# Cross-attention kernel: the self-attention mask goes into PSUM by an identity matmul, and the first two contexts are loaded and measured ahead of the self-attention

## The chip, the cores and the metric

The kernel runs on one core of one Trainium2 chip. The metric is device time in microseconds (us), lower is better. A core has TensorE (PE), VectorE (DVE), ScalarE (ACT), GpSimd (POOL) and SyncE (SP), each with an instruction queue of its own that runs in order; here DMAs are issued by SP, some of the first by ACT.

## The reference, cut to what matters

Two attention layers over 32 batches, 56 tokens (T) of 128 channels (C), 16 heads (H) of 8 channels, and a context of 1500 rows (J).

```python
# layer 0: self-attention with a causal and a padding mask
x = layernorm(tgt, ln1); q, k, v = heads(x @ sa_wqkv)
wei = einsum('bhtd,bhsd->bhts', q, k) * scale
wei = where(causal, wei, -inf); wei = where(tgt_padding_mask[:, None, None, :], -inf, wei)
result = tgt + merge(softmax(wei) @ v) @ sa_wproj + sa_bproj
# layer 0: cross-attention on the context, and a feed-forward path
xq, xs = layernorm(result, ln2), layernorm(src, ln2)
result += merge(softmax(heads(xq @ ed_wq) @ heads(k2).T * scale) @ v2) @ ed_wproj + ed_bproj
result += relu(layernorm(tgt, ln3) @ ff_w1 + ff_b1) @ ff_w2 + ff_b2
# layer 1: cross-attention on the same context without a layer norm of it, residual, layer norm
```

`src` is the same context in both layers; only layer 0 normalises its rows (mean and variance over 128 channels).

## The kernel before

The program is a row of stages with a barrier of all engines between them: `setup` (parameters, constants), `projections_and_ff`, `self_attention`, then for each layer `cross_attention` and `after_cross`. Within a stage each engine runs its own list of steps, written out by hand, and semaphores order them; the middle steps are a hardware loop of two steps.

`self_attention` works on 16 pairs of batches (item j, buffer u = j mod 2). Its step p touches several items at once:

- POOL, `gpsimd_step`: `divide(p+1)` (L522), `block_keys(p+3)` (L514, two instructions), `extend_residual(p-1)` (L528), `reciprocal_deviation(p-1)` (L534, a power), `low_queries(p-2)` (L539).
- DVE, `vector_step`: `normalise(p-2)` (L547, waits for POOL's power), `denominators(p+1)` (L552 the sum, L555 the reciprocal that POOL's divide waits for), `residual_and_statistics(p-1)`, `mask_and_shift(p+2)`: two additions of the mask `bias` to the scores in PSUM (L562), the maximum over SBUF (L566), the subtraction of the maximum over SBUF (L569).
- ACT: copies between PSUM and SBUF, and the exponential of `p+1` (L600), which waits for L569.
- PE, `tensor_step`: `turn_probabilities(p)` (L648), `project_out(p-1)` (L657), `transpose_xhat(p-2)` (L664, waits for L547), `score(p+2)` (L636), `project_queries(p-2)`, `weigh_values(p)` (L673).

The mask table `bias` for all items (`[128, NP, T]`) is made once by one DVE instruction (L741) in a block of its own ahead of the steps.

`cross_attention` works on 32 items (one batch each). In layer 0 its start is a chain: SP loads contexts 0 and 1 (L837) and copies the queries (L857, 12 DMAs for each item); DVE takes statistics of context 0 (L913, L920, L922), POOL the power -1/2 (L884), DVE the statistics of context 1 and then the normalised context 0 (`normalise_first`, L891, twelve instructions); PE transposes it (L1018), projects keys, and scores all keys for the maxima (L1051, DVE L938); the first real scores are L1075. POOL meanwhile sets constants (L880), blocks queries (L865), expands queries (L875, after their copies) and normalises context 1 (L899, L904); SP copies the split keys (L847) before the first L1075. From there each item takes one pipelined step.

## Time and profile before

| | |
|---|---|
| median of 3 runs (lowest to highest) | 1864.5 us (1864.39 to 1865.25) |
| the profiled execution: its time, its span | 1865.56 us, 1863.8 us |
| busy in the span: PE, PEld, DVE, ACT, POOL | 90%, 72%, 72%, 62%, 34% |
| stages on the span's clock (us) | setup 0 to 17, projections 19 to 74, self-attention 77 to 235, cross-attention of layer 0 from 237 |

PE is TensorE's matmuls, PEld its weight loads, which overlap PE. Line numbers (L569) are those of the kernel before. A timeline line gives start, duration, engine, line, operation, output and inputs, how often it repeats (x2: the duration is that of all), and in brackets how long the engine had been idle before it and who released it. "SPq" is SP's issuing of DMAs. The granted clock of TensorE (PEclk) is 1.00 at 2.4 GHz and 0.50 at 1.2 GHz.

### The profile page before, as it was taken

Reading aid. Unit: us, or ns where it says so; the run is one execution under the profiler, and the core shown is the slowest. Engines: PE = TensorE matmul, PEld = TensorE weight load, DVE = VectorE, ACT = ScalarE, POOL = GpSimd, SP = SyncE. Lnnn points to the kernel's source line nnn. Section 1 sums busy time; section 2 is a strip of 40 time slices with the busy share of each in tenths; the row PEclk is TensorE's granted clock in tenths of the full one; section 3 lists DMA queues with packets and bytes.
Section 4 is the critical chain, followed back from the end, with each engine's and each line's share of the span. In section 5 each row is a group of like instructions: output and inputs, shape, how many; then the busy total and the mean of one; then the engine's idle time right before and its main releaser. Section 6 shows DMA issues by size and latency. Waiting matters only on the chain. (4 is left out here: it accounts for less than half of the span.)

```text
span 1863.8 us, 57150 instructions
## 1 busy us (share of the span) xinstructions
PE 1674.4 (90%) x20836; PEld 1348.3 (72%) x20836; DVE 1344.9 (72%) x3027; ACT 1150.4 (62%) x1501; POOL 638.8 (34%) x577
## 2 busy tenths in 40 slices
PE   5677739999999999999998579999999999999994
PEld 4544427888888888888886458888888888888874
DVE  3478658888888888888873357777777777777755
ACT  2255535666666666666665546666666666666662
POOL 1278644444445555544440211111111111111103
PEclk9889969999999999999998889999999999999998
DMA  3000036665555555555651166666666666666630
GB/s 58 1 1 0 1 92 145 141 136 136 136 136 136 138 138 138 137 138 139 140 112 44 39 133 138 138 138 138 138 138 140 140 140 140 139 137 139 136 71 21
DMA packets 92241, 206.97 MB, mean 111 GB/s; under 512 B 53532, under 2 KB 59452, under 8 KB 92156
## 3 DMA queue, kind: packets, MB, share of 16 engines
q1 hardware_dynamic: 90188, 204.85, 49.6%
q10 hardware_dynamic: 1968, 0.96, 0.3%
q8 instruction: 56, 0.92, 0.2%
q14 instruction: 29, 0.24, 0.1%
HBM read 51.83 MB, written 0.92 MB: 28 GB/s over the span
## 5 line engine op out<-in xcount | busy, mean ns | idle before, releaser
L938 DVE TENSOR_REDUCE c_part_max<-ps 128x1 f32<-128x500 f32 x1344 | 827.6, 670 | 239.4 <-PE ps L1051 229.8
L971 ACT ACTIVATE c_probs<-ps 125x896 f32<-125x896 f32 x768 | 700.3, 916 | 220.5 <-PE ps L1075 141.9
L1075 PEld LDWEIGHTS ps<-c_q_op,c_k_op 103*125 103x125 f32 x3072 | 428.4, 189 | 154.2 <-issue 66.7
L1051 PE MATMUL ps<-c_k_hi,c_q_blk 128*128 128x500 f32 x1344 | 502.0, 443 | 5.0 <-DVE c_k_lo L929 2.8
L1075 PE MATMUL ps<-c_q_op,c_k_op 103*125 103x224 f32 x3072 | 479.0, 285 | 30.2 <-issue 13.5
L875 POOL TENSOR_TENSOR c_q_op<-c_q_parts,quad_mask 96x224 fp32r<-96x224 f32 x256 | 136.0, 560 | 875.4 <-DMA c_q_parts<-oT_all 671.3
L1091 PE MATMUL ps<-c_probs,c_v_op 125*32 125x168 f32 (+1 forms) x12288 | 324.0, 262 | 0.0
L1091 PEld LDWEIGHTS ps<-c_probs,c_v_op 125*32 125x32 f32 x12288 | 284.6, 111 | 43.1 <-ACT c_probs L971 15.1
L1051 PEld LDWEIGHTS ps<-c_k_hi,c_q_blk 128*128 128x128 f32 x1344 | 225.7, 190 | 79.0 <-DVE c_part_max L938 53.5
L1032 PE MATMUL ps<-c_ctxT,wk 128*128 128x500 f32 x384 | 197.3, 599 | 0.5 <-ACT c_ctxT L978 0.5
L1063 PE MATMUL ps<-wv,c_ctxT 128*125 128x128 f32 x1536 | 193.8, 276 | 0.0
L1063 PEld LDWEIGHTS ps<-wv,c_ctxT 128*125 128x125 f32 x1536 | 182.7, 188 | 10.4
L978 ACT ACTIVATE c_ctxT<-ps 128x1000 f32<-128x1000 f32 x64 | 64.4, 1006 | 174.8 <-PE ps L1018 174.8
L1001 ACT ACTIVATE c_v_op<-ps 125x1024 f32<-125x1024 f32 (+1 forms) x128 | 104.2, 816 | 100.6 <-PE ps L1063 100.6
L929 DVE SCALAR_TENSOR_TENSOR c_k_lo<-ps,cols,c_k_hi 128x500 fp32r<-128x500 f32 x96 | 70.8, 738 | 61.7 <-ACT c_k_hi L987 60.1
L865 POOL TENSOR_TENSOR c_q_blk<-q_hi,head_mask 128x896 fp32r<-128x896 f32 x64 | 108.0, 1688 | 14.0 <-PE ps L1051 14.0
L884 POOL TENSOR_TENSOR c_rstd<-c_ve,minus_half 125x12 f32<-125x12 f32 x32 | 72.6, 2268 | 83.8 <-DVE c_ve L922 83.8
L913 DVE BATCH_NORM_STATS2 c_stats<-c_raw 125x6 f32<-125x128 f32 x384 | 82.2, 278 | 14.8 <-DMA c_raw<-in_ctx_dram 14.7
L904 POOL TENSOR_TENSOR c_xhat<-c_xhat,c_rstd 125x1536 f32<-125x1536 f32 x31 | 85.4, 2754 | 2.4
L953 DVE TENSOR_TENSOR c_q_op<-ps,ident 7x896 fp32r<-7x896 f32 x64 | 69.4, 1084 | 22.7 <-PE ps L1057 20.7
L899 POOL TENSOR_TENSOR c_xhat<-c_raw,c_mv 125x1536 f32<-125x1536 f32 x31 | 85.6, 2762 | 0.0
L987 ACT ACTIVATE c_k_hi<-ps,cols 128x500 fp32r<-128x500 f32 x96 | 65.3, 681 | 20.6 <-DMA c_k_op<-c_k_hi 18.0
(139 smaller groups left out, 1394.5 us busy)
## 6 DMA issues: line engine op xcount, KB each, us to landing
c_k_op<-c_k_hi SPq DMA_DIRECT2D x512, 187.5 KB, 5.5
c_raw<-in_ctx_dram SPq DMA_DIRECT2D x64, 750.0 KB
c_k_op<-c_k_lo SPq DMA_DIRECT2D x256, 187.5 KB, 5.6
c_q_parts<-q_hi SPq DMA_DIRECT2D x512, 7.0 KB, 4.0
c_q_parts<-oT_all SPq DMA_DIRECT2D x256, 7.0 KB, 2.8
x_all<-in_x_dram SPq DMA_DIRECT2D x1, 896.0 KB
out_dram<-p_yb SPq DMA_DIRECT2D x8, 112.0 KB, 1.8
w<-in_L_xattn_ff_w_dram ACTq DMA_DIRECT2D x1, 256.0 KB
```

Source lines behind the costliest of these rows:

```text
L865: nc.gpsimd.tensor_tensor(q_blk[u][:, :, :], qT.unsqueeze(1).to_broadcast([C, H, T]), s["head_mask"][:, :].unsqueeze(2).to_broadcast([C, H ...
L875: nc.gpsimd.tensor_tensor(q_op[u][0:96, g, :, :], parts.unsqueeze(1).to_broadcast([96, GH, T]), s["quad_mask"][0:96, :].unsqueeze(2).to_br ...
L899: nc.gpsimd.tensor_tensor(xhat[u][:, :, :], raw[u][:, :, :], mv[:, :, 0:1].to_broadcast([JP, NT, C]), ALU.subtract).then_inc(m["centred"], 1)
L904: nc.gpsimd.tensor_tensor(xhat[u][:, :, :], xhat[u][:, :, :], rstd[:, :].unsqueeze(2).to_broadcast([JP, NT, C]), ALU.mult).then_inc(m["nor ...
L938: nc.vector.tensor_reduce(part_max[:, i // 3, i % 3:i % 3 + 1], ps[:, 4 + i % 3, 0:JB], AX.X, ALU.max).then_inc(m["max_done"], 1)
L971: nc.scalar.activation(probs[(NT * u + n) % NB][:, :].rearrange("p (a n) -> p a n", a=2), ps[0:JP, 2 * k:2 * k + 2, 0:2 * GT], ACT.Exp).th ...
L1001: nc.scalar.activation(v_op[u][:, 8 * part:8 * part + tiles, 0:H * VH].rearrange("p n (h e) -> p n h e", e=VH)[:, :, :, 0:D], ps[0:JP, 2 * ...
L1032: nc.tensor.matmul(ps[:, 4 + a, 0:JB], wk[:, :], ctxT[:, JB * a:JB * a + JB], start=True, stop=True).then_inc(m["k_projected"], 1)
L1051: nc.tensor.matmul(ps[:, 4 + a, 0:JB], rows, k_hi[:, JB * a:JB * a + JB], start=True, stop=True).then_inc(m["max_scored"], 1)
L1063: mm = nc.tensor.matmul(ps[0:JP, 2 * k + n // 4 - 2 * part, C * (n % 4):C * (n % 4) + C], ctxT[:, JP * n:JP * n + JP], wv[:, :], start=Tru ...
L1075: mm = nc.tensor.matmul(ps[0:JP, 2 * k + g // 2, GT * (g % 2):GT * (g % 2) + GT], k_op[u][:, g, JP * n:JP * n + JP], q_op[u][:, g, :, :].r ...
L1091: mm = nc.tensor.matmul(ps[32 * g:32 * g + 32, 7, c0:c1], v_op[u][:, n, GH * VH * g + v0:GH * VH * g + v0 + 32], probs[(NT * u + n) % NB][ ...
```

## The change

The mask of an item is made one step ahead in a small buffer (`stage_bias`), put into PSUM by two matmuls of an identity in fp32r with the mask as moving operand, and the scores are accumulated onto it. DVE takes the maximum from PSUM and subtracts it from PSUM (`shift`), so that the two additions are gone; `score` now waits for `shifted` of the item before, and not for `masked`. The buffers and semaphores of the cross-attention of layer 0 for raw contexts, statistics, variances and reciprocal deviations are set up ahead of everything; SP loads contexts 0 and 1 in `setup`, and DVE and POOL take their statistics and powers in the first steps of the self-attention. The mean/variance and reciprocal-deviation buffers become double.

```diff
 # setup, SP, behind the DMAs of the mask
+                for u in range(2):
+                    load_context(nc, sp, ctx, c0["raw"][u], u, c0["m"][f"loaded{u}"])
                 sp.wait_ge(m["mask_loaded"], 32)
...
+def context_statistics(nc, dve, raw, stats, q, u, tiles, m):
+    if tiles[0] == 0:
+        dve.wait_ge(m[f"loaded{u}"], 8 * (q - u) + 16)
+    for n in tiles:
+        nc.vector.bn_stats(stats[:, n, :], raw[:, n, :]).then_inc(m["stat"], 1)
+def context_variances(nc, dve, stats, mv, ve, q, m):
+    if not (isinstance(q, int) and q == 0):
+        dve.wait_ge(m["rstd_done"], q)
+    if not (isinstance(q, int) and q < 2):
+        dve.wait_ge(m["normed"], q - 1)
+    wait_alone(dve, m["gates"], m["stat"], NT * (q + 1))
+    for n in range(NT):
+        nc.vector.bn_aggr(mv[:, n, :], stats[:, n, :]).then_inc(m["aggr"], 1)
+    dve.wait_ge(m["aggr"], NT * (q + 1))
+    nc.vector.tensor_scalar(ve[:, :], mv[:, :, 1], EPS, None, ALU.add).then_inc(m["ve_done"], 1)
+def context_deviation(nc, pool, s, ve, rstd, q, m):
+    if not (isinstance(q, int) and q < 2):
+        pool.wait_ge(m["normed"], q - 1)
+    pool.wait_ge(m["ve_done"], q + 1)
+    nc.gpsimd.tensor_tensor(rstd[:, :], ve[:, :], s["minus_half"][0:JP, :], ALU.pow
+                            ).then_inc(m["rstd_done"], 1)
...
 # self_attention
-    def mask_and_shift(dve, j, u):
+    def stage_bias(dve, j, u):
+        dve.wait_ge(*m.done("scored", j - 2))
+        nc.vector.scalar_tensor_tensor(out=bias[u][:, :].unsqueeze(1), in0=s["pad"][:, bass.ds(j, 1), :],
+                                       scalar=MASKED, in1=s["causal"][:, :].unsqueeze(1),
+                                       op0=ALU.mult, op1=ALU.add).then_inc(m["bias_staged"], 1)
+    def shift(dve, j, u):
         dve.wait_ge(*m.done("scored", j))
-        dve.wait_ge(*m.done("exped", j - 2))
-        for half in range(2):
-            hs = slice(8 * half, 8 * half + 8)
-            nc.vector.tensor_tensor(scores[u][:, hs, :], ps[:, 4 + half, 0:8 * T].rearrange("p (h t) -> p h t", t=T),
-                                    bias[:, bass.ds(j, 1), :].to_broadcast([128, 8, T]), ALU.add
-                                    ).then_inc(m["masked"], 1)
-        dve.wait_ge(*m.done("masked", j))
-        nc.vector.tensor_reduce(negmax[u][:, :], scores[u][:, :, :], AX.X, ALU.max, negate=True
+        masked = ps[:, 4:6, 0:8 * T].rearrange("p a (h t) -> p a h t", t=T)
+        nc.vector.tensor_reduce(negmax[u][:, :].rearrange("p (a h) -> p a h", a=2), masked, AX.X, ALU.max, negate=True
                                 ).then_inc(m["maximum"], 1)
         dve.wait_ge(*m.done("maximum", j))
-        nc.vector.tensor_tensor(scores[u][:, :, :], scores[u][:, :, :],
-                                negmax[u][:, :].unsqueeze(2).to_broadcast([128, H, T]), ALU.add
-                                ).then_inc(m["shifted"], 1)
+        dve.wait_ge(*m.done("exped", j - 2))
+        nc.vector.tensor_tensor(scores[u][:, :, :].rearrange("p (a h) t -> p a h t", a=2), masked,
+                                negmax[u][:, :].rearrange("p (a h) -> p a h", a=2).unsqueeze(3).to_broadcast(
+                                    [128, 2, 8, T]), ALU.add).then_inc(m["shifted"], 1)
...
 # score, PE
-        wait_alone(pe, m["pe_gates"], *m.done("masked", j - 1))
+        pe.wait_ge(*m.done("bias_staged", j))
+        wait_alone(pe, m["pe_gates"], *m.done("shifted", j - 1))
+        for half in range(2):
+            nc.tensor.matmul(ps[:, 4 + half, 0:8 * T], ident_r[:, :],
+                             bias[u][:, :].unsqueeze(1).to_broadcast([128, 8, T]),
+                             start=True, stop=False, skip_group_check=True)
...
 # gpsimd_step
         if has(3):
             block_keys(pool, p + 3, 1 - u)
+        if isinstance(p, int) and p == -2:
+            for q in range(2):
+                context_deviation(nc, pool, s, c0["ve"], c0["rstd"][q], q, c0["m"])
...
 # vector_step
+        if has(3):
+            stage_bias(dve, p + 3, 1 - u)
+        if isinstance(p, int) and p == -3:
+            for q in range(2):
+                context_statistics(nc, dve, c0["raw"][q], c0["stats"][q], q, q, range(NT), c0["m"])
+                context_variances(nc, dve, c0["stats"][q], c0["mv"][q], c0["ve"], q, c0["m"])
         if has(-2):
             normalise(dve, p - 2, u)
...
         if has(2):
-            mask_and_shift(dve, p + 2, u)
+            shift(dve, p + 2, u)
...
 # the block ahead of the steps, DVE
-            nc.vector.scalar_tensor_tensor(out=bias[:, :, :], in0=s["pad"][:, :, :], scalar=MASKED,
-                                           in1=s["causal"][:, :].unsqueeze(1).to_broadcast([128, NP, T]),
-                                           op0=ALU.mult, op1=ALU.add).then_inc(m["prepared"], 1)
+            nc.vector.tensor_copy(ident_r[:, :], s["ident"][:, :]).then_inc(m["prepared"], 1)
...
 # cross_attention, start: SP, POOL, DVE
-            load(sp, 0, 0)
-            load(sp, 1, 1)
+            if layer == 1:
+                load(sp, 0, 0)
+                load(sp, 1, 1)
...
-            if layer == 0:
-                reciprocal_deviation(pool, 0)
...
             if layer == 0:
-                row_statistics(dve, 0, 0, range(NT))
-                variances(dve, 0, 0, True)
-                row_statistics(dve, 1, 1, range(NT))
                 normalise_first(dve)
-                variances(dve, 1, 1, False)
```

## Rows read from the trace of the kernel before

**Rows 1.** Windows, self-attention steady stretch: us, busy per engine, clock, DMA share, GB/s.

```profile
140.00:205.00 65.00, 48.22 (x386) 28.51 (x387) 54.41 (x87) 37.09 (x82) 53.20 (x47) 1.00 0.00 0
```

**Rows 2.** Timeline, one step of the self-attention, POOL and DVE, and POOL's later divide.

```profile
144.00 3.33 POOL L514 TENSOR_TENSOR a_kblk<-a_kT,head_mask 128x896 f32<-128x896 f32 x2
...
145.82 2.46 DVE L569 TENSOR_TENSOR a_scores<-a_scores,a_negmax 128x896 f32<-128x896 f32 x1
...
147.30 1.30 POOL L528 TENSOR_TENSOR resid<-resid,a_r 112x128 f32 x1
...
149.23 0.35 DVE L547 TENSOR_SCALAR a_xhat<-a_r,a_mv,a_rstd 112x128 f32<-112x128 f32 x1 [0.94 <-POOL a_rstd L534]
...
151.02 1.69 POOL L522 TENSOR_TENSOR a_probs<-a_probs,a_rden 128x896 f32<-128x896 f32 x1 [1.53 <-DVE a_rden L555]
...
194.08 1.69 POOL L522 TENSOR_TENSOR a_probs<-a_probs,a_rden 128x896 f32<-128x896 f32 x1 [1.44 <-DVE a_rden L555]
```

**Rows 3.** Waits, 140 to 205 us: waiter, releaser, us in total, times, longest.

```profile
PE ps L664 <- DVE a_xhat L547: 10.7, 8, 1.4
```

**Rows 4.** Durations by line, whole stage: ns min/median/max, first and last start.

```profile
L562 DVE TENSOR_TENSOR a_scores<-ps,a_bias x32: 561/615/626, 85.5 to 212.6; 128x448 f32<-128x448 f32 x32
L569 DVE TENSOR_TENSOR a_scores<-a_scores,a_negmax x16: 1092/2426/2466, 87.8 to 214.4; 128x896 f32<-128x896 f32 x16
...
L528 POOL TENSOR_TENSOR resid<-resid,a_r x16: 449/1298/1303, 113.6 to 230.6; 112x128 f32 x10, 112x128 f32<-112x128 f32 x6
```

**Rows 5.** Timeline, fp32r matmuls back to back in the cross-attention.

```profile
272.44 0.93 PE L1051 MATMUL ps<-c_k_hi,c_q_blk 128*128 128x500 f32 x3
```

**Rows 6.** Timeline, the start of the self-attention.

```profile
77.39 1.03 DVE L741 SCALAR_TENSOR_TENSOR a_bias<-pad,causal 128x896 f32<-128x896 uint8 x1
...
78.72 6.62 POOL L514 TENSOR_TENSOR a_kblk<-a_kT,head_mask 128x896 f32<-128x896 f32 x4 [17.90 <-SPq L745]
...
87.79 1.09 DVE L569 TENSOR_TENSOR a_scores<-a_scores,a_negmax 128x896 f32<-128x896 f32 x1
...
91.35 1.69 POOL L522 TENSOR_TENSOR a_probs<-a_probs,a_rden 128x896 f32<-128x896 f32 x1 [6.02 <-DVE a_rden L555]
```

**Rows 7.** Timeline, the start of the cross-attention of layer 0.

```profile
236.79 1.78 POOL L880 MEMSET c_v_op<- 125x2016 f32 x1 [1.67 <-POOLq L113]
...
238.53 1.69 POOL L865 TENSOR_TENSOR c_q_blk<-q_hi,head_mask 128x896 fp32r<-128x896 f32 x1
242.61 2.49 SPq L857 DMA_DIRECT2D c_q_parts<-oT_all  x4
245.08 2.42 DVE L913 BATCH_NORM_STATS2 c_stats<-c_raw 125x6 f32<-125x128 f32 x12 [12.56 <-DMA c_raw<-in_ctx_dram]
...
248.84 2.28 POOL L884 TENSOR_TENSOR c_rstd<-c_ve,minus_half 125x12 f32<-125x12 f32 x1 [8.62 <-DVE c_ve L922]
...
253.26 8.13 DVE L891 TENSOR_SCALAR c_xhat<-c_raw,c_mv,c_rstd 125x128 f32<-125x128 f32 x12
...
261.45 2.76 PE L1018 MATMUL ps<-ident,c_xhat 125*128 125x125 f32 x12 [27.46 <-DVE c_xhat L891]
...
265.00 2.76 POOL L899 TENSOR_TENSOR c_xhat<-c_raw,c_mv 125x1536 f32<-125x1536 f32 x1
...
276.00 2.82 SPq L847 DMA_DIRECT2D c_k_op<-c_k_hi  x4
...
276.94 1.02 PE L1018 MATMUL ps<-ident,c_xhat 125*128 125x125 f32 x8
...
285.50 0.79 PE L1075 MATMUL ps<-c_q_op,c_k_op 103*125 103x224 f32 x4
```

**Rows 8.** Durations of the twelve instructions of L891: ns min/median/max.

```profile
L891 DVE TENSOR_SCALAR c_xhat<-c_raw,c_mv,c_rstd x12: 328/336/2800, 253.3 to 261.1; 125x128 f32<-125x128 f32 x12
```

**Rows 9.** DMA issues of the page: KB each, median us from issue to landing.

```profile
c_k_op<-c_k_hi SPq DMA_DIRECT2D x512, 187.5 KB, 5.5
...
c_q_parts<-oT_all SPq DMA_DIRECT2D x256, 7.0 KB, 2.8
```

More of the change, by code:

```diff
@@ L100, in build @@
-        for layer in (0, 1):
-            with ExitStack() as own:
-                cross_attention(nc, s, own, ps, ctx, layer)
-            with ExitStack() as own:
-                after_cross(nc, s, own, ps, layer, out)
+        with ExitStack() as first:
+            c0 = {"m": first.enter_context(semaphores(nc, "c0_", CROSS_NAMES)),
+                  "raw": [first.enter_context(nc.sbuf_tensor(f"c0_raw{u}", [JP, NT, C], F32)) for u in range(2)],
+                  "stats": [first.enter_context(nc.sbuf_tensor(f"c0_stats{u}", [JP, NT, 6], F32)) for u in range(2)],
+                  "mv": [first.enter_context(nc.sbuf_tensor(f"c0_mv{u}", [JP, NT, 2], F32)) for u in range(2)],
+                  "ve": first.enter_context(nc.sbuf_tensor("c0_ve", [JP, NT], F32)),
+                  "rstd": [first.enter_context(nc.sbuf_tensor(f"c0_rstd{u}", [JP, NT], F32)) for u in range(2)]}
+            with ExitStack() as own:
+                before_cross(nc, s, own, ps, x, ctx, mask, w, c0)
+            with ExitStack() as own:
+                cross_attention(nc, s, own, ps, ctx, 0, c0)
@@ new lines, in build, with before_cross @@
+        with ExitStack() as own:
+            after_cross(nc, s, own, ps, 0, out)
+        with ExitStack() as own:
+            cross_attention(nc, s, own, ps, ctx, 1, None)
+        with ExitStack() as own:
+            after_cross(nc, s, own, ps, 1, out)
+def before_cross(nc, s, own, ps, x, ctx, mask, w, c0):
+    for name, shape in (("wqkv", [C, 3 * C]), ("wproj", [C, C]), ("wproj_heads", [C, GH, C]), ("w1", [C, FF]), ("w2", [C, 4, C]),
+                        ("ed_wkv", [C, 2 * C]), ("b1_cols", [C, 4]), ("causal", [128, T]),
+                        ("causal_low", [128, T]), ("wq0", [C, C]), ("x_all", [PT, NP, C])):
+        s[name] = own.enter_context(nc.sbuf_tensor(name, shape, F32))
+    s["pad"] = own.enter_context(nc.sbuf_tensor("pad", [128, NP, T], U8))
+    setup(nc, s, own, ps, x, ctx, mask, w, c0)
+    with ExitStack() as inner:
+        inputs = {name: inner.enter_context(nc.sbuf_tensor(name, shape, F32)) for name, shape in (
+            ("a_qT", [C, TOK]), ("a_kT", [C, B, T]), ("a_v", [T, B, C]), ("a_x_b", [PT, NP, C]))}
+        with ExitStack() as own:
+            projections_and_ff(nc, s, own, ps, inputs)
+        with ExitStack() as own:
+            self_attention(nc, s, own, ps, inputs, c0)
@@ L476, in run_steps, with self_attention @@
         step(eng, i, i % 2, lambda k, i=i: 0 <= i + k < count)
-def self_attention(nc, s, own, ps, inputs):
+def self_attention(nc, s, own, ps, inputs, c0):
     def two(name, shape):
         return [own.enter_context(nc.sbuf_tensor(f"a_{name}{u}", shape, F32)) for u in range(2)]
-    bias = own.enter_context(nc.sbuf_tensor("a_bias", [128, NP, T], F32))
+    ident_r = own.enter_context(nc.sbuf_tensor("a_ident_r", [128, 128], F32R))
+    bias = [own.enter_context(nc.sbuf_tensor(f"a_bias{u}", [128, T], F32R)) for u in range(2)]
     q_pair, v_pair, kblk = two("q_pair", [C, 2, 64]), two("v_pair", [T, 2, C]), two("kblk", [C, 2, H, T])
@@ L500, in self_attention @@
     TH = H // TJ
-    per = {"k_blocked": 2, "q_staged": 1, "v_staged": 1, "scored": 1, "masked": 2, "maximum": 1, "shifted": 1,
+    per = {"k_blocked": 2, "q_staged": 1, "v_staged": 1, "bias_staged": 1, "scored": 1, "maximum": 1, "shifted": 1,
            "exped": 1, "denom_done": 1, "rden_done": 1, "p_turned": TJ, "p_read": TJ, "divided": 1, "weighed": 1,
@@ L1194, in vector_step @@
         if ahead and layer == 0:
-            variances(dve, b + 2, u, False)
+            variances(dve, b + 2, u)
         maxima(range(1, 12))
```

75 lines of the change are left out of this document (25 added, 50 removed).

## The prediction

> **What bounds the kernel now.** I read the windows first, to split the span into stages. The change touches only the seams ahead of the long cross-attention loop of layer 0; that loop, and all of layer 1, keep their instructions. So I read two stretches in the timeline: the self-attention's step, and the start of the first cross-attention.
>
> In the steady self-attention a step lasts 8.61 us: the divides at 151.02 and 194.08 are five steps apart [rows 2]. No engine is full; PE runs at granted clock 1.00, its 2.4 GHz level, and is busy 48.2 of 65 us [rows 1]. What closes is a circle of POOL and DVE. POOL blocks keys for 3.33 us, extends the residual, takes a power; for that DVE waits 0.94 us ahead of normalise (L547); DVE then sums and takes the reciprocal; for that POOL waits 1.53 us ahead of the next divide [rows 2]. Whatever lengthens one POOL instruction in this circle lengthens the step. One is lengthened: the residual (L528) takes 1.30 us in the median and 0.45 at best [rows 4]. It starts as the key blocking ends and is done only 0.32 us after L569, the subtraction of the maximum, which itself takes 2.43 us in the median and 1.09 at best, having begun in the middle of the key blocking [rows 2, 4]. The two engines hold each other up: DVE waits for POOL's instruction, then POOL for DVE's. The additions of the mask, which read one operand from PSUM, never show this: 561 to 626 ns in 32 cases [rows 4]. PE waits on the same circle, 10.7 us in 8 steps, for L547 [rows 3].
>
> At the start of the cross-attention PE has nothing for 27.46 us: DVE waits 12.56 us (stage change included) until context 0 has landed, then statistics, a power, the statistics of context 1, and twelve normalising instructions in 8.13 us; only at 261.45, 24.66 us after the stage's start, do the transposes begin [rows 7]. The first real scores come 24.05 us later, at 285.50 [rows 7].
>
> **The change, part by part.**
>
> *The step of the self-attention.* The new subtraction reads the scores from PSUM and one operand from SBUF, the form of L562, so I take it as not held up by POOL: 1.1 to 1.25 us (two L562 are 1.23, the free L569 1.09) [rows 4]. The maximum stays near 1.1. DVE loses two L562 and half of L569, but DVE's own time is not the circle; what counts is that L528 falls from 1.30 to 0.45: -0.85 a step. If the PSUM form were held up after all, this term is 0; if nothing else comes, -0.85 is its other end.
>
> `stage_bias` is new: two SBUF operands, 56 columns; from L562 and the free L569 the slope is 1.06 ns a column and the fixed part 0.14 us, so 0.2 us (estimate) [rows 4]. It follows directly on the subtraction, which now ends while POOL still blocks keys. The trace has no such instruction beside POOL (L741 ran alone). Nearest is L569, also with two SBUF operands, which waits for POOL's instruction and then holds the next one: so +0.2 on L528, in the circle. The other end is 0. I take 0.2. The Trainium skill, "SBUF — State Buffer", section "Who interferes with whom", says that a VectorE instruction with two SBUF inputs contends with a GpSimd one that reads SBUF, and one with a single SBUF input does not. By that the subtraction goes free and `stage_bias` is what the change brings back: 7.96 us a step; without its second half 7.76.
>
> PE gets two matmuls of 448 columns in fp32r. Three such matmuls of 500 columns take 0.93 us including the drain of the last, of the order of 0.2 us each in a row [rows 5]; so 0.4 to 0.45 for two, their weight loads for the most part behind the work ahead. PE's own circle is 8.61 less the 1.34 that it waits for L547 [rows 3] = 7.27, plus 0.43 = 7.70. That stays under the 7.96 of POOL and DVE, so it is hidden by the wait for L547; without that cover it would be the whole 0.43. `score` now waits for `shifted` of the item before: in the loop that lies ahead of L547, for which PE waits anyway. It waits for `bias_staged` too, one step old by then. Behind both stand the query projection and the weighing of values.
>
> So 8.61 - 0.85 + 0.2 = 7.96, and over the 12 steps between items 2 and 14 that is -7.8 us (ends: -10.2, +2.4). In the last two items ACT's copies and PE set the pace; I count nothing.
>
> *The first steps of the self-attention.* The block ahead loses L741 (1.03) and gains a copy of 128 columns (estimate 0.28 by the slope above): -0.75 [rows 4, 6]. Then DVE has to take both contexts' statistics before it may shift item 0, and the variances of context 1 wait for the power of context 0, which stands on POOL behind four key blockings. Before, the subtraction of item 0 ended 10.16 us after those began (87.79 + 1.09 - 78.72) [rows 6]. Now: 6.62 of key blocking, 2.28 the power, 1.34 from the end of statistics to the next power (aggregates and variance, 247.50 to 248.84), 0.2 bias, 1.1 maximum, 1.15 subtraction = 12.7 [rows 6, 7]. With one more bias ahead of the sum this is +2.7 on the first divide (91.35 before) and from there on all that follows (ends: +1.5, if POOL's freer second item makes some good; +3.5). The wait of the second `score` for `shifted` lies beside the exponential, sum and divide of item 0.
>
> *The loads in setup.* Two issues more on SP, in front of a wait for the mask that SP has anyway; in its queue they stand behind the mask. I count 0, at most +1 for a later mask. The projections use no DMA, and a load of this size landed 8.3 us after its stage began (245.08) [rows 7], so the data are there long before 78 us; if not, DVE's first step would wait.
>
> *The start of the cross-attention.* Loads, statistics and both powers are gone from it. DVE can begin L891 at once. POOL's memset and key mask run until 240.22, 3.43 us after the start [rows 7]. L891 was held up by POOL (336 ns in the median, 2800 at most) [rows 8]. With one or two of the twelve through by then and the rest at 0.34: 6.5 us (ends: 4.0 unheld, 8.1 as before). So the transposes start at 6.55 and not at 24.66: -18.1.
>
> What could be late next? POOL's context 1: query copies issued by about 7.6 and landed by 10.5 (2.8 to land), expansion about 1.8 (four quarters of L865), memset 1.78, L865 1.69, two of 2.76: ready at 21.3 [rows 7, 9]. PE asks for it 15.5 us after its first transposes (276.94), at 22.0. And SP: 24 query copies take 15.2, then a load, then three times 2.82 for the keys: 24.0, landed at 29.5; PE asks at 30.6 [rows 7, 9]. Both just fit; I take 18.0 (ends: 13 if one is some 5 us late, 20.6).
>
> *Inside the loop of layer 0* the changed waits are looser than the old ones, on doubled buffers: 0.
>
> **Sum.** -18.0 - 7.8 + 2.7 - 0.75 = -23.9. The profiled execution took 1865.56 (span 1863.8 and 1.8 around it), which gives 1841.7. It lies 1.1 above the median of the runs; against that, 1840.6. I say 1841.
>
> **The rivals.**
>
> A, as above: 1841, within 1837 to 1845; chance 0.62.
>
> B, the subtraction from PSUM is still held up by POOL: the loop gives nothing and pays the bias, 18.0 + 0.75 - 2.7 - 2.4 = 13.7, so 1851. For it: L569's wait does not itself say which operand causes it. Against: 32 undisturbed L562. 0.08.
>
> C, a queue at the cross-attention's start becomes late: POOL's context 1 or SP's key copies, with margins of 0.7 and 1.1 us. Up to 5 us lost: 1841 to 1846. 0.18.
>
> D, better: no hold-up by `stage_bias`, L891 unheld, a shorter start: -20.6 - 10.2 + 1.5 - 0.75 = -30, so 1835. 0.08.
>
> E, the other side: PE's clock falls to its lower level in the self-attention. PE's matmuls are busy 6.4 us a step at 1.00 [rows 1]; at half the clock a step would come to 7.7 + 6.4 = 14.1 or somewhat less, 12 x 5.5 = 66 us lost, against 16 won elsewhere: about 1914. It decides from a step of about 10.3 us (16 won plus 3.7, over 12 steps, on 8.61). Against it: the clock holds 1.00 now with waits of 1.3 us in every step [rows 1, 3], and the change fills PE more. The Trainium skill, "TensorE: Matmul & The Clock Gate", section "HAM oscillation — how this bites in real kernels", says that TensorE is throttled again where it idles between bursts; by that rule E would need longer idling than now. 0.04.
>
> **How the numbers follow.** 0.2% (3.7 us) is about what a measurement of this kernel can tell from no change. A to D are all faster by more than that, E is slower. Faster 0.95, same 0.01, slower 0.04. The range 1834 to 1849 takes in A, C and D and leaves out B and E, 0.12 by these chances; I make it no narrower because the margins in C are of the size of my errors.
>
> **What would show it.** In the profile after: L528's successor near 0.45 to 0.65 us and the new subtraction near 1.2 in the loop; divides 7.8 to 8.0 us apart; `stage_bias` stretched to over 0.5 us in the steps in which it waits for POOL; the first divide some 15.3 us after the first key blocking; the first transposes of the cross-attention about 6.5 us after the stage's start, and its first real scores about 30.6. Wrong would be: steps that stay at 8.6 (B), PE waiting for context 1 or the copied keys (C), a granted clock of 0.50 in the steps (E).

## The result, and the profile after

The changed kernel takes 1855.12 us in the median of 6 runs (1850.21 to 1857.18), the kernel before 1864.29 us in the same session (1861.44 to 1865.25): ratio 0.9948, 95% interval 0.9932 to 0.9963. That is 9.2 us faster, and I had predicted 23 us with a range that ended at 1849. The direction was right, the size was not, and the range missed it.

The profiled execution has a span of 1852.4 us (before: 1863.8), so 11.4 us less. Where the span goes can be followed from seam to seam, with forecast and measurement side by side:

| stretch | before | after | change | forecast |
|---|---|---|---|---|
| until the steps of the self-attention begin | 78.72 | 77.95 | -0.77 | -0.75 |
| from there to the first divide | 12.63 | 15.01 | +2.38 | +2.7 |
| first to last divide (16 items) | 127.59 | 121.24 | -6.35 | -7.8 |
| last divide to the start S of the cross-attention | 17.85 | 17.68 | -0.17 | 0 |
| S to the first real scores | 48.71 | 42.10 | -6.61 | -18.0 |
| first real scores to the second join of the maxima | 20.58 | 22.85 | +2.27 | 0 |
| from there to the end of the span | 1557.72 | 1555.57 | -2.15 | 0 |

The second join of the maxima is the place from which the steps of the long loop of layer 0 begin to be alike, 306.08 us before and 296.83 after: -9.25. Of the last row, 2.2 us lie in that loop's 30 equal steps (687.05 us before, 684.83 after); in the runs below, whose loop is the same, they take 684.8 to 690.7 us, so I count the difference as no effect. One term is far off: the start of the cross-attention. The first row and the fourth scatter: in profiles whose instructions there are the same, the steps begin between 77.7 and 79.3 us, and 16.7 to 17.9 us lie between the last divide and S.

The first steps of the self-attention, timeline of the changed kernel (start, duration, engine, line; in brackets what the engine waited for), to be read against [rows 6]:

```profile
77.48 0.16 DVE L812 CAST a_ident_r<-ident 128x128 fp32r<-128x128 f32 x1
...
77.95 6.62 POOL L569 TENSOR_TENSOR a_kblk<-a_kT,head_mask 128x896 f32<-128x896 f32 x4 [17.04 <-SPq L814]
...
88.32 2.27 POOL L180 TENSOR_TENSOR c_rstd<-c_ve,minus_half 125x12 f32<-125x12 f32 x1 [1.36 <-DVE c_ve L173]
...
89.39 1.09 DVE L626 TENSOR_TENSOR a_scores<-ps,a_negmax 128x896 f32<-128x896 f32 x1
...
92.96 1.69 POOL L577 TENSOR_TENSOR a_probs<-a_probs,a_rden 128x896 f32<-128x896 f32 x1 [2.37 <-DVE a_rden L610]
```

The contexts' statistics stand ahead of the first subtraction, and POOL's second power waits for them: the first divide comes 15.0 us after the first key blocking (15.3 worked out). In the loop the three instructions that should show the mask's half, by line (ns min, median and max):

```profile
L626 DVE TENSOR_TENSOR a_scores<-ps,a_negmax x11: 1091/1091/1092, 110.1 to 192.3; 128x896 f32<-128x896 f32 x11
...
L583 POOL TENSOR_TENSOR resid<-resid,a_r x11: 448/453/458, 113.1 to 195.2; 112x128 f32 x10, 112x128 f32<-112x128 f32 x1
...
L615 DVE SCALAR_TENSOR_TENSOR a_bias<-pad,causal x11: 206/295/1686, 111.1 to 193.3; 128x56 fp32r<-128x56 f32 x10, 128x56 fp32r<-128x56 uint8 x1
```

The subtraction from PSUM is never held up (1.09 us, against 2.43 in the median of [rows 4]), the residual falls to 0.45, and the hold-up moves to `stage_bias` (up to 1.69). One step of the loop, timeline:

```profile
151.32 1.09 DVE L626 TENSOR_TENSOR a_scores<-ps,a_negmax 128x896 f32<-128x896 f32 x1
...
151.49 1.06 PE L710 MATMUL ps<-ident,a_probs 128*56 128x128 f32 x8
...
153.38 1.08 PE L710 MATMUL ps<-ident,a_probs 128*56 128x128 f32 x8 [0.83 <-ACT a_probsT L663]
...
154.01 1.07 ACT L663 ACTIVATE a_probsT<-ps 56x512 f32<-56x512 f32 x2 [0.30 <-PE ps L710]
...
154.99 0.94 ACT L657 ACTIVATE a_probs<-a_scores 128x896 f32<-128x896 f32 x1
...
155.71 0.64 PE L693 MATMUL ps<-a_bias,a_ident_r 128*128 128x448 f32 x2
...
155.96 1.09 DVE L607 TENSOR_REDUCE a_denom<-a_probs 128x16 f32<-128x896 f32 x1 [0.61 <-ACT a_probs L657]
156.27 1.72 PE L698 MATMUL ps<-a_kblk,a_q_pair 128*64 128x448 f32 x8
...
157.41 1.69 POOL L577 TENSOR_TENSOR a_probs<-a_probs,a_rden 128x896 f32<-128x896 f32 x1 [2.15 <-DVE a_rden L610]
```

What ends last here is not POOL's instruction but ScalarE: its exponential for the next item (L657) stands behind the four reads of the turned probabilities (L663), though the subtraction it needs was done at 152.41. DVE's sum waits 0.61 us for it and POOL's divide 2.15 us for the sum. Such a step lasts up to 8.65 us and the next 7.83; the two kinds draw together towards the end. Over items 2 to 14 the mean is 8.16 (8.62 before).

The start of the cross-attention, timeline (SPq: SP issuing transfers), against [rows 7]:

```profile
237.79 2.76 PE L1067 MATMUL ps<-ident,c_xhat 125*128 125x125 f32 x12 [8.57 <-DVE c_xhat L947]
...
247.50 0.47 SPq L153 DMA_DIRECT2D c_raw<-in_ctx_dram  x1
248.09 2.43 SPq L908 DMA_DIRECT2D c_k_op<-c_k_hi  x4
...
253.53 2.82 SPq L908 DMA_DIRECT2D c_k_op<-c_k_hi  x4
...
256.40 0.47 SPq L153 DMA_DIRECT2D c_raw<-in_ctx_dram  x1
259.20 0.17 DVE L994 TENSOR_REDUCE c_negmax<-c_part_max 128x7 f32<-128x21 f32 x1
...
273.98 1.25 ACT L1036 ACTIVATE c_k_hi<-ps,kv_bias 128x500 fp32r<-128x500 f32 x2 [18.48 <-DMA c_k_op<-c_k_hi]
273.98 1.15 PE L1124 MATMUL ps<-c_q_op,c_k_op 103*125 103x224 f32 x4 [10.95 <-issue]
```

S is 231.88. The transposes start at S+5.9 (forecast 6.55), the maxima are joined at S+27.3, the last key copy is issued by S+24.5 (forecast 24.0). All of that came as forecast. But PE then has no work for 11 us: the copied keys, for which ScalarE waits too, land just ahead of 273.98, S+42, 17.6 us after the last issue and not 5.5 [rows 9]. The windows of this stretch (behind the length the busy us of PE, PEld, DVE, ACT and POOL; the last three columns are the granted clock of TensorE, the busy share of the 16 DMA engines, and GB/s):

```profile
255.00:260.00 5.00, 3.14 (x8) 1.34 (x8) 4.60 (x10) 0.49 (x1) 1.69 (x1) 0.97 1.05 180
260.00:265.00 5.00, 3.04 (x4) 0.67 (x2) 1.85 (x7) 0.00 (x0) 0.00 (x0) 0.69 0.59 111
265.00:270.00 5.00, 0.00 (x0) 0.00 (x0) 1.39 (x8) 0.00 (x0) 0.00 (x0) 0.65 0.31 79
270.00:275.00 5.00, 1.02 (x5) 1.05 (x6) 0.24 (x1) 1.02 (x2) 0.00 (x0) 0.50 0.31 94
```

Until about 262 all 16 DMA engines are busy; from then until the keys are there the share is 0.31, which is 5 of 16. So a few engines still work while eleven stand idle, and the granted clock falls to 0.50 (1.2 GHz) as PE idles. Directly ahead of the key copies SP issues the load of context 2, 750 KB (247.50); in the kernel before, that load came 9 us ahead of them.

### The profile page after: what moved, and what is told of

Same layout as the page of the kernel before. It is cut to its first block and busy times, and to the rows that moved or that the text cites. A ratio compares the mean times of both kernels' runs of the same rounds, so it can differ in the third digit from the quotient of the medians.

```text
span 1852.4 us, 57224 instructions
## 1 busy us (share of the span) xinstructions
PE 1687.1 (91%) x20868; PEld 1354.9 (73%) x20868; DVE 1320.8 (71%) x3011; ACT 1149.7 (62%) x1501; POOL 628.7 (34%) x577
## 5 line engine op out<-in xcount | busy, mean ns | idle before, releaser
L1002 DVE TENSOR_TENSOR c_q_op<-ps,ident 7x896 fp32r<-7x896 f32 x64 | 69.3, 1083 | 21.0 <-PE ps L1106 17.6
L978 DVE SCALAR_TENSOR_TENSOR c_k_lo<-ps,kv_bias,c_k_hi 128x500 fp32r<-128x500 f32 x96 | 67.6, 730 | 17.8 <-ACT c_k_hi L1036 16.5
```

The source lines that it names most:

```text
L978: nc.vector.scalar_tensor_tensor(out=k_lo[:, JB * a:JB * a + JB], in0=ps[:, 4 + a, 0:JB], scalar=k_bias, in1=k_hi[:, JB * a:JB * a + JB].b ...
```

## The experiments

My theory after the comparison: (1) the load of context 2 delays the key copies behind it; (2) in the self-attention the place of the exponential closes a circle. Rivals: the copies are slow by themselves or because of the load behind them; the bias matmuls or the staged bias set the step. A reference for all runs is this table; times are from each run's trace, ratios are against runs of the kernel before on the same chip. That kernel's medians lay between 1864.29 and 1870.64 us in these sessions, so kernels of different sessions are compared by ratio.

| kernel | S | first real scores | second join | step, items 2 to 14 | ratio [95%] |
|---|---|---|---|---|---|
| before | 236.79 | 285.50 | 306.08 | 8.62 | 1 |
| changed | 231.88 | 273.98 | 296.83 | 8.16 | 0.9948 [0.9932, 0.9963] |
| keys_first | 232.18 | 262.38 | 290.07 | 8.16 | 0.9888 [0.9862, 0.9915] |
| load2_early | 232.67 | 262.89 | 283.51 | 8.15 | 0.9856 [0.9831, 0.9882] |
| load3_late | 231.43 | 274.06 | 294.70 | 8.15 | 0.9933 [0.9907, 0.9958] |
| load_split | 233.06 | 265.73 | 287.51 | 8.15 | 0.9827 [0.9808, 0.9847] |
| mask_alone | 228.27 | 276.96 | 296.92 | 8.16 | 0.9941 [0.9918, 0.9964] |
| contexts_alone | 237.28 | 279.38 | 300.23 | 8.62 | 0.9967 [0.9954, 0.9981] |
| bias_table | 231.89 | 274.27 | 296.98 | 8.22 | 0.9942 [0.9923, 0.9960] |
| no_bias_mm | 229.41 | 271.81 | 292.47 | 7.90 | one run |
| exp_first | 236.77 | 279.97 | 302.58 | 8.69 | 0.9974 [0.9958, 0.9991] |
| exp_between | 221.20 | 263.75 | 286.65 | 7.78 | one run |
| project_between | 240.16 | 282.22 | 302.87 | 8.74 | one run |
| all_three | 220.86 | 251.07 | 271.60 | 7.77 | 0.9820 [0.9800, 0.9840] |
| two_edits | 222.60 | 252.80 | 273.43 | 7.77 | 0.9829 [0.9801, 0.9857] |
| split_and_two | 222.43 | 252.62 | 273.37 | 7.77 | 0.9747 [0.9728, 0.9766] |

**The late keys.** Three orders on SP, each with one move:

```diff
 keys_first, load2_early and load3_late, layer 0 alone
   copy_queries(sp, 0, 0, True)
+  load2_early: sp.wait_ge(m["normed"], 1); load(sp, 2, 0)
   copy_queries(sp, 1, 1, True)
+  keys_first: copy_keys(sp, 0, 0, True)
   sp.wait_ge(m["normed"], 1); load(sp, 2, 0)   # load2_early: no longer here
   copy_keys(sp, 0, 0, True)                    # keys_first: no longer here
   ...
   sp.wait_ge(m["normed"], b + 2)
+  load3_late, b == 0: sp.wait_ge(m["copied"], CPY)
   load(sp, b + 3, 1 - u)
```

> Only the order on SP at the start of the first cross-attention is changed: the twelve key copies of context 0 are issued ahead of the load of context 2. Theory (the copies land late because the load of a context stands ahead of them in the DMA engines): issued by about S+23.5 (S is the stage's start), landed by S+29.5 in place of S+42.1, first real scores at about S+30, the wait of PE of 11 to 12 us gone and with it the 2.3 us lost to the lower clock behind it: 1841 to 1844 us, ratio to the kernel before 0.988 to 0.990. Rival 1 (the copies are slow by themselves, or by the 24 query copies ahead of them): landed at S+40 or later, 1855 us, 0.995. Rival 2 (the load behind them slows them as well): landed between S+33 and S+40, 1847 to 1853 us.

> Only the load of context 2 is moved on SP: behind the first twelve query copies in place of all 24, so about 8 us ahead of the key copies, as far as it stood ahead of them in the kernel before. Theory (collision of that load with the key copies): the load lands by about S+15, the key copies by S+30, first real scores at S+30: 1841 to 1844 us, ratio 0.988 to 0.990. Rival (the load of context 3, issued right behind the key copies, is what holds them up): landed at S+38 or later, 1852 to 1855 us. Second rival (slow by themselves): S+42, 1855 us.

> Only the load of context 3 is held back on SP until the key copies of context 0 have landed; the load of context 2 stays directly ahead of them. Theory (the load ahead is what delays the copies): they land at S+40 to S+42 as before and PE waits as long; context 3 comes some 15 us later, which its statistics in step 0 may feel: 1855 to 1859 us, ratio 0.995 to 0.997. Rival (the load behind them shares the engines and slows them): landed by S+32, first real scores there, 1843 to 1846 us, 0.989 to 0.990.

Measured: with the keys first, 1851.26 us and real scores at S+30.2; with the load early, 1844.46 us and S+30.2; with the load behind held back, 1856.61 us and S+42.6. The load ahead is the cause; the load behind has no part in it, and the copies are not slow by themselves. By ratio the early load won more than written (0.9856 where 0.988 to 0.990 was written) and holding back the load behind cost nothing that shows (0.9933, 0.995 to 0.997 written). With the early load PE starts its real scores right behind the maxima's rows:

```profile
240.31 0.47 SPq L153 DMA_DIRECT2D c_raw<-in_ctx_dram  x1
...
248.43 2.48 SPq L908 DMA_DIRECT2D c_k_op<-c_k_hi  x4
...
256.80 0.47 SPq L153 DMA_DIRECT2D c_raw<-in_ctx_dram  x1
...
260.52 0.17 DVE L994 TENSOR_REDUCE c_negmax<-c_part_max 128x7 f32<-128x21 f32 x1
...
262.89 1.78 PE L1124 MATMUL ps<-c_q_op,c_k_op 103*125 103x224 f32 x4
```

Its second join comes 22.57 us before that of the kernel before. Keys first, whose ratio is as written, gives away 6.6 us of that; its timeline shows why:

```profile
262.38 1.47 PE L1124 MATMUL ps<-c_q_op,c_k_op 103*125 103x224 f32 x4
...
266.47 2.42 DVE L161 BATCH_NORM_STATS2 c_stats<-c_raw 125x6 f32<-125x128 f32 x12 [5.37 <-DMA c_raw<-in_ctx_dram]
...
269.58 0.79 PE L1100 MATMUL ps<-c_k_hi,c_q_blk 128*128 128x500 f32 x1 [4.89 <-DVE c_k_lo L978]
```

Now the load is what lands late, and DVE, in order, holds the low keys of the next item behind the statistics that wait for it; PE waits 4.89 us. The granted clock from the first real scores to the second join is 0.80 there, and 0.95 with the early load. An order that merely swaps the two moves the wait from ScalarE and PE to DVE.

Why one load should do this was still open. It was tried by changing nothing but the shape of the loads (the waits for them count twice as much):

```diff
-    sp.dma_start(raw[:, :, :]..., ctx...[:, bass.ds(q, 1), :]).then_inc(loaded, 16)
+    for lo, hi in ((0, 112), (112, JP)):
+        sp.dma_start(raw[lo:hi, :, :]..., ctx...[lo:hi, bass.ds(q, 1), :]).then_inc(loaded, 16)
```

> The changed kernel with each context loaded by two transfers, rows 0 to 111 and rows 112 to 124, in place of one of 125 rows; places and order on SP stay. Theory (the load of 125 rows runs on five of the 16 DMA engines, and the key copies' share on those five stands behind it): with the load spread, 3 MB (0.75 of the load, 2.25 of the copies) move at the 175 to 200 GB/s seen while all 16 are busy, 15 to 17 us from S+15.6, so key copies landed at S+31 to S+33 in place of S+42.1; second join of maxima 8 to 12 us earlier, 1844 to 1849 us, ratio to the kernel before 0.988 to 0.991. Rival (the bytes ahead of them delay the copies, whichever engines carry them, or the two transfers run on few engines as well): landed at S+38 or later, 1852 to 1856 us.

Measured: 1838.13 us, real scores at S+32.7. The windows of this run, in the same columns as above:

```profile
255.00:260.00 5.00, 3.54 (x11) 1.63 (x11) 5.00 (x9) 1.22 (x2) 1.21 (x2) 1.00 1.03 205
260.00:265.00 5.00, 3.70 (x5) 1.25 (x5) 3.83 (x15) 0.00 (x0) 0.71 (x1) 0.66 1.02 205
265.00:270.00 5.00, 4.04 (x16) 2.91 (x16) 3.00 (x10) 3.68 (x6) 0.00 (x0) 0.73 0.32 93
```

All 16 engines stay busy until 265, where the changed kernel had 0.59 from 260 on. The same bytes now cost 2.5 us (S+32.7 against S+30.2 with the load out of the way) and not 11.9, so the other 9.4 are the engines: a load of 125 rows runs on five engines, and the part of each key copy that falls to those five stands behind it. The Trainium skill, "DMA: Bandwidth & Descriptors", section "Why a DMA increments its semaphore by 16 and not by 1", gives the rule: a transfer runs on the largest number of engines up to 16 that divides its outermost size, which is 5 for 125 rows and 16 for 112 or for the 32 rows of a key copy. The measured share of 0.31 and this run agree with it. The run went further than expected (ratio 0.9827 where 0.988 to 0.991 was written): the start of layer 1 has the same collision. In the changed kernel, timeline:

```profile
1058.94 0.47 SPq L153 DMA_DIRECT2D c_raw<-in_ctx_dram  x1
1059.52 2.55 SPq L908 DMA_DIRECT2D c_k_op<-c_k_hi  x4
...
1085.36 1.15 PE L1124 MATMUL ps<-c_q_op,c_k_op 103*125 103x224 f32 x4 [9.49 <-issue]
```

PE waits 9.49 us there too. With split loads the time from the first to the second join of layer 1 fell from 34.01 to 28.47 us, and the seam between the layers' joins from 90.46 to 88.35. The kernel before has 33.63 and 90.48: both kernels had been paying for that. The first of these gains is clear of the scatter (31.7 to 34.3 us in the runs with loads of 125 rows), the seam's is not (89.0 to 92.3).

**The two halves of the change, each alone.**

```diff
 mask_alone: the kernel before with stage_bias, shift, the bias matmuls and ident_r
 contexts_alone: the changed kernel with mask_and_shift and the bias table of before
```

> The kernel before with the mask's half of the change alone: bias matmuls in PSUM, maxima from PSUM, the bias staged in each step; contexts are loaded and measured in the cross-attention as before. Theory (the two halves add up): step 8.2 to 8.3 us in place of 8.61, the self-attention shorter by 6 to 7 us, the block ahead by 0.75, the cross-attention's start as before: 1856.5 to 1858 us, ratio 0.9960 to 0.9968. Rival (the loop's gain is paid back in the last steps or at the change of stage): 1862 to 1865 us, ratio 0.999 to 1.000.

> The changed kernel with the old mask (added and shifted on VectorE, bias table in the block ahead): the contexts' half alone. Theory (halves add up): steps of 8.6 us as before, +2.4 us on the first divide from the statistics there, and at the cross-attention's start first real scores at S+42 as in the changed kernel, with key copies landed late: -6.6 us there, -2.3 given back by the lower clock, +2.4 ahead, so 1861 to 1864 us, ratio 0.998 to 1.000. Rival (the halves hinder each other, the statistics cost the loop of the changed kernel its gain): less than 1859 us, ratio under 0.997.

Measured: 1858.11 us (ratio 0.9941) and 1860.64 us (0.9967). The mask's half does a little better than written (steps of 8.16 us where 8.2 to 8.3 was written, ratio 0.9941 where 0.9960 to 0.9968 was). At the second join it stands 9.16 us ahead of the kernel before, which is all that the whole change has there (9.25): beside the mask, the contexts' half gains 3.7 us from S on (64.95 us to the second join, against 68.65) and loses 3.6 ahead of S. Of that, 2.5 us are the statistics ahead of the first divide (92.96 against 90.42, both from steps that begin at 77.9). The rest lies behind the last divide (17.7 against 16.0 us to S) and in the loop (0.6 the other way), and was not followed up. Alone, the contexts' half is 5.85 us ahead at the second join, and its ratio is on the side of the rival that said the halves hinder each other in the loop. They don't there: the steps are 8.62 and 8.16 us alone, and 8.16 together. But 9.16 and 5.85 make 15.0, and together they give 9.25. Stretch by stretch, two places account for the missing 5.8 (the rest goes 0.6 the other way). From scores to join the clock came back sooner in the contexts' half alone (20.85 us against 22.85, with the same late keys at S+42.1); with 0.6 that the mask's half alone takes less there, this is 2.6. Behind the last divide each half alone takes less than either kernel (16.0 and 15.7 us, against 17.9 and 17.7), 3.8 together; why is open.

**The step of the self-attention.** Three prices and two reorderings. First the table in place of the staged bias, the bias matmuls left out (so the mask is missing from the scores, though the bias is still staged and waited for), and the exponential moved:

```diff
 bias_table
-  bias = [... [128, T], F32R) for u in range(2)]   # stage_bias in each step
+  bias = ... [128, NP, T], F32R                     # filled once, in the block ahead
 no_bias_mm
-  nc.tensor.matmul(ps[:, 4 + half, 0:8 * T], ident_r[:, :], bias[u]..., start=True, stop=False)
 exp_first
+  if has(1): exponential(act, p + 1, 1 - u)
   if has(0): read_probabilities(act, p, u)
-  if has(1): exponential(act, p + 1, 1 - u)
```

> The changed kernel with the bias as a table of all items, filled in the block ahead (about 1 us there) as in the kernel before, but in the form that the matmul reads; nothing is staged in the steps. Theory A (the step of 8.24 us is a circle of turn, reads, exponential, sum and divide, in which the staging has no part): step 8.15 to 8.25 us, first divide about 1.7 us earlier, 1853 to 1856 us. Rival (the staging, held up by POOL's key blocking for up to 1.7 us, is what keeps the step above the forecast 7.96): step 7.8 to 7.95 us, 12 steps x 0.3 to 0.4 = 4 to 5 us, with the rest 1848 to 1851 us.

> The changed kernel without the two bias matmuls: the mask is left out of the scores, the bias is still staged and waited for. Prices PE's share. If PE's own circle (7.92 us a step) sets the step in every second step: 8.24 less 0.2 to 0.5, so 7.8 to 8.0 us. If the circle through ScalarE and POOL sets it: 8.15 to 8.25 us, no change to be seen. The probabilities are those without a mask, which changes no duration.

> The changed kernel with one edit: in a step of the self-attention ScalarE computes the exponential of the next item ahead of the four reads of this item's turned probabilities. Theory (the exponential's place behind the reads closes the circle that sets the step): DVE's wait of 0.6 us for it goes, POOL's wait of 2.15 us ahead of the divide shrinks, step 7.9 to 8.0 us, bounded next by PE's own 7.9 or by POOL: 12 x 0.25 to 0.35 = 3 to 4 us, 1851 to 1852 us. Rival (POOL and PE set the step anyway, and reads that start later hold up PE's turns and weighing): step 8.2 us or more, 1855 to 1860 us.

Measured: steps of 8.22, 7.90 and 8.69 us. With the table the first divide came 14.7 us after the first key blocking, 0.3 sooner and not the 1.7 written. The staged bias costs the loop nothing, however long POOL holds it up: the rival that named it falls. Without the bias matmuls the step is 0.26 us shorter (in one run), so these are not hidden, as the prediction had them. And the theory of the exponential seemed to fall, since moving it made the step longer. Its timeline and windows show what happened:

```profile
156.26 1.06 PE L710 MATMUL ps<-ident,a_probs 128*56 128x128 f32 x8
...
157.43 0.94 ACT L657 ACTIVATE a_probs<-a_scores 128x896 f32<-128x896 f32 x1
158.27 1.06 ACT L663 ACTIVATE a_probsT<-ps 56x512 f32<-56x512 f32 x2
...
158.99 1.08 PE L710 MATMUL ps<-ident,a_probs 128*56 128x128 f32 x8 [1.67 <-ACT a_probsT L663]
```

```profile
150.00:185.00 35.00, 28.16 (x216) 17.66 (x215) 19.76 (x41) 20.13 (x45) 25.55 (x25) 0.94 0.00 0
```

The first two reads, for which PE waits ahead of its third quarter, now stand behind the exponential; PE waits 1.67 us there in place of 0.83. The granted clock, 1.00 in these steps in both kernels, falls for parts of some steps (0.94 in the mean; steps of 9.5 to 9.8 us at 0.85 to 0.87 among others of 8.1 to 8.4, which ran at 1.00). So even the steps at the full clock are no shorter than before: the place matters, and this one is wrong. Between the second and third read neither PE nor DVE should wait:

```diff
 exp_between
-  read_probabilities(act, p, u)
+  read_probabilities(act, p, u, (0, 1))
   exponential(act, p + 1, 1 - u)
+  read_probabilities(act, p, u, (2, 3))
 project_between
-  turn_probabilities(pe, p, u)
+  turn_probabilities(pe, p, u, (0, 1))
   project_out(pe, p - 1, 1 - u)
+  turn_probabilities(pe, p, u, (2, 3))
```

> The changed kernel, with ScalarE's exponential of the next item placed between the second and the third of the four reads of turned probabilities. The run with the exponential ahead of all four made steps of 8.69 us, since the first two reads, for which TensorE waits ahead of its third quarter, came late. Here they come first. Theory (TensorE's own circle of 7.92 us sets the step where DVE's sum does not come late; the sum waits for the exponential in every second step): the wait of DVE's sum goes, steps all alike at 7.9 to 8.05 us in place of 7.83 and 8.5 in turn, 12 x 0.15 to 0.25 = 2 to 3 us. Rival (the steps alternate for another reason, the wait for POOL's power): 8.1 to 8.2 us.

> The changed kernel, with TensorE's output projection of the item before placed between the second and the third quarter of the turned probabilities, where TensorE waits 0.83 us for ScalarE's read. Theory (with the two bias matmuls TensorE's own circle sets the step, and they are not hidden): its circle falls from 7.92 to about 7.1 us and the step goes to what POOL and DVE set, 7.85 to 7.95 us, as in the run without the bias matmuls (7.90): 12 x 0.25 = 3 us. Rival (TensorE is not what holds the step; leaving out the bias matmuls shortened the maximum's wait instead): step 8.1 to 8.2 us.

Measured: 7.78 us a step with the exponential between the reads, every step from the third on between 7.73 and 7.83 but the last; 8.74 us with the projection between the quarters, steps between 7.7 and 10.6. The first, timeline:

```profile
148.43 1.06 ACT L663 ACTIVATE a_probsT<-ps 56x512 f32<-56x512 f32 x2
149.15 1.08 PE L710 MATMUL ps<-ident,a_probs 128*56 128x128 f32 x8 [0.83 <-ACT a_probsT L663]
149.38 0.94 ACT L657 ACTIVATE a_probs<-a_scores 128x896 f32<-128x896 f32 x1
...
150.89 1.07 DVE L607 TENSOR_REDUCE a_denom<-a_probs 128x16 f32<-128x896 f32 x1
...
152.33 1.69 POOL L577 TENSOR_TENSOR a_probs<-a_probs,a_rden 128x896 f32<-128x896 f32 x1 [1.45 <-DVE a_rden L610]
```

The sum no longer waits, POOL waits 1.45 us in place of 2.15, and the two kinds of step are gone. S comes at 221.20 in place of 231.88, 10.7 us where 2 to 3 were written: 4.6 are the 12 steps, 3.7 the first two and the last, 2.2 lie behind the last divide. That the projection fills PE's wait of 0.83 us was expected to do as much; alone it does harm. In 80 us of its loop DVE's sum waits 8.4 us for the exponential (3.3 in the changed kernel), and the granted clock is 0.87 in one stretch of 35 us. PE's wait of 0.83 us was real, but what stands between the quarters delays the last two reads and the exponential behind them; from item 2 on the steps that ran at 1.00 took 7.7 to 8.9 us, 8.3 in the mean, and those of 9.4 to 10.6 us ran at 0.82 to 0.87. So most of the harm is in the steps at the lower clock; that the longer waits brought it down is not shown.

**Versions that beat both kernels.**

```diff
 all_three: load2_early + exp_between + project_between
 two_edits: load2_early + exp_between
 split_and_two: two_edits + load_split
```

> The changed kernel with the load of context 2 issued behind the first twelve query copies, the exponential between the second and third read, and the output projection between the second and third quarter. If the three mend what was found: step 7.85 to 7.95 us (3 us less than the changed kernel over the loop), key copies landed by the time of the maxima's rows, second join of maxima 13 us earlier for the copies and 3 for the steps: 16 us under the changed kernel's span, 1836 to 1840 us, ratio to the kernel before 0.984 to 0.986. If the shorter steps only move the wait to the last items of the stage: 1840 to 1843 us, as the run with the early load alone.

> The changed kernel with the load of context 2 issued behind the first twelve query copies and the exponential between the second and the third read; the output projection stays behind the fourth quarter. If the projection's place gave nothing (steps of 7.78 us with it and without it in the two runs before): step 7.77 us, first real scores within 0.5 us of the run with all three edits, 1832 to 1838 us, ratio to the kernel before 0.981 to 0.984. If it was the projection's place that kept TensorE ahead in that run: 1837 to 1841 us, 0.985 to 0.987.

> The version with the load of context 2 issued early and the exponential between the reads, with each context loaded by two transfers as well. The copies landed in time there already, so if nothing else waits for a load: the same within 2 us, 1832 to 1837 us. If the later loads on five engines still delay key copies of the long loops by tenths of a us in each of their steps (steps of 22.83 to 23.5 us): 1828 to 1832 us. The extra issue on SP, about 0.5 us a context, should cost nothing, since SP waits in the loops.

Measured: 1833.94, 1835.09 and 1823.68 us. All three edits and two give the same steps (7.77) and the same way from S to the real scores (30.2): with the exponential in its place, the projection's place is worth nothing. The split loads add some 10 us (spans 1834.0 and 1823.6), more than written, and again at the start of layer 1 (first to second join 30.42 us against 33.89, seam 88.88 against 90.72), and the steps of its long loop are now alike (30 steps in 684.78 us against 686.94; the changed kernel has 685.00). The best version is 2.5% faster than the kernel before.

## Why the prediction was wrong, step by step

- **The block ahead** (-0.75): right in kind, the copy takes 0.16 us where the table took 1.03. That the seam moved by just -0.77 is luck, since its place scatters by 1.6 us. **The first steps** (+2.7): right, +2.38. The mask's half alone reaches the first divide 12.5 us after the first key blocking, so the contexts' statistics cost 2.5.
- **The subtraction from PSUM** is free of POOL, and the residual falls by 0.85 us: right; rival B is out. That `stage_bias` would take the hold-up: right, up to 1.69 us. That this comes back into the circle (+0.2): wrong, the table in its place saves nothing.
- **The two bias matmuls** "hidden by the wait for L547": wrong in half. They take 0.56 us of PE (155.71 to 156.27) where I had 0.43, and 0.26 of it is in the step. The wait that was to hide them, 1.34 us a step before, is there in six of the ten steps from 115 to 195 us and sums to 2.9 us. With the exponential between the reads the step is 7.78 with these matmuls in it, so the 0.26 is shown for the changed kernel's order alone.
- **The step** 7.96 us: measured 8.16. The circle that I read in [rows 2] is one of POOL and DVE; the change shortened it until another came up, from the turned probabilities over ScalarE's four reads and the exponential behind them to DVE's sum. That is shown by the exponential between the reads (7.78). I had looked for what ends last before the change and not for what stands next to it. Over the loop that is -6.35 in place of -7.8.
- **The normalising and the transposes** at S+6.55: right, S+5.9; POOL's context 1 ready at S+21.3: measured S+20.3.
- **The step that failed**: "SP: 24 query copies take 15.2, then a load, then three times 2.82 for the keys: 24.0, landed at 29.5". The issue was right (24.5). The landing was taken from the median of [rows 9], 5.5 us, which comes nearly all from the loops, where the load is issued 4 to 7 us ahead of the copies; with one directly ahead it was 17.6. In the same sentence I put a load in front of the copies and gave it no time in the transfer engines, though I had read 8.3 us for such a load elsewhere. That is 11.4 of the 14.7 us that are missing at the second join. The 2.27 behind it go with the granted clock, 0.50 after PE's idle time: of the profiles with keys as late, four with a clock of 0.79 to 0.80 over this stretch (the changed kernel, `bias_table`, `exp_first`, `exp_between`) took 22.6 to 22.9 us, and four with 0.90 to 0.92 (`load3_late`, `contexts_alone`, `no_bias_mm`, `project_between`) 20.6 to 20.9.
- **Rival C** (0.18) had the place but not the mechanism: it looked at when the copies are issued and what margin is left, and the issue was in time. Its price, "some 5 us", was bounded by nothing that I had read, and rows for it were there. In the kernel before, the start of layer 1 has the very order that the change makes in layer 0, a load directly ahead of the first key copies:

```profile
1069.89 0.47 SPq L837 DMA_DIRECT2D c_raw<-in_ctx_dram  x1
...
1070.48 2.43 SPq L847 DMA_DIRECT2D c_k_op<-c_k_hi  x4
...
1076.09 2.63 SPq L847 DMA_DIRECT2D c_k_op<-c_k_hi  x4
...
1096.39 1.25 ACT L987 ACTIVATE c_k_hi<-ps,cols 128x500 fp32r<-128x500 f32 x2 [16.48 <-DMA c_k_op<-c_k_hi]
1096.39 1.15 PE L1075 MATMUL ps<-c_q_op,c_k_op 103*125 103x224 f32 x4 [9.02 <-issue]
```

ScalarE waits for these copies until 17.7 us after their last issue, the 17.6 of the changed kernel. In layer 0 of the kernel before the same load moves alone with five of 16 engines busy, as in this view (the busy share of all DMA engines in tenths, from 226 to 292 us in 40 slices):

```profile
DMA  0000000233333341000000333204899999333208
```

The threes early on are the two contexts, those in the middle context 2, before the key copies raise it to nine; the three at the end are context 3. A share of 0.3 while a load is alone says that five engines carry it, and what falls to those five behind it waits.

With the keys landing as forecast, the early load shows what the sum would have given: 22.57 us at the second join, against 23.9 predicted.

## What to carry to other kernels

When a stage loses its wait, write down for each transfer behind it what is issued directly ahead of it and on how many engines that runs: the issue times can be right to half a microsecond and the landing 12 us off. A load whose row count has no large divisor up to 16 can be cut in two: here 112 and 13 rows in place of 125 were alone worth 16 us of span, and neither kernel had it. And on an in-order engine an instruction whose inputs have long been ready, behind others that wait, is worth moving; where to, the timeline says: behind the last one that somebody else is waiting for.

## What the runs showed that I had not expected

The mask's half alone was worth as much as the whole at the second join (9.16 and 9.25 us), though the contexts' half alone gained 5.85 there: what doesn't add up lies behind the last divide, where the cause is open, and in the clock after the late keys. The granted clock of TensorE fell in the self-attention for edits that hold up ScalarE's reads (0.87 to 0.94 over 35 us), and steps of 9.5 us and more stand beside others of 8.1 to 8.4 there. And single steps of the long loops, 22.7 to 22.9 us as a rule, take up to 24.5 in some profiles at a granted clock of 1.00 (`load3_late`, `all_three`), and 28.7 once at 0.88 (`no_bias_mm`). The best version has none, but neither has the changed kernel, and `load_split` has one of 23.3, so that the 125 rows cause them is not shown.
